# Layer 2's selective scan: four of sixteen states weighed by C through TensorE and ScalarE

## The edit

States 8, 10, 12 and 14 of every chunk but an image's last are turned: the scan writes to SBUF, TensorE transposes the state in eight blocks of 128x128 into PSUM, ScalarE copies it back to Q scaled by C (now one number for each partition), and TensorE adds it to the sum with the scaled block as weights and the identity as moving data. C is transposed once for each chunk (`turn_rows`, `copy_ct`). GpSimd weighs states 1, 4 and 7, VectorE the other nine. EARLY is dropped, and state 7 takes the PSUM buffers like the rest. Rows and steps of a chunk run one chunk ahead at states 0 to 3, Softplus at state 5.

```diff
-POOL_STATES = (1, 4, 7, 10, 13, 17, 20, 23, 26, 29)
+TURNED_STATES = (8, 10, 12, 14)
+POOL_STATES = (1, 4, 7, 17, 20, 23)
-                s.EARLY = take(w)
+                s.CT = [take(4 * 2 * SN) for _ in range(2)]
+            def is_turned(s, u):
+                return u % SN in TURNED_STATES and u // SN < KDIR * NCH - 1
 # TensorE
+            def turn_rows(g):
                 e.wait_ge(S2.rows_copied, g + 1)
                 if g:
                     e.wait_ge(S2.dt_made, 2 * g)
+                for t in range(4):
+                    r = nc.tensor.transpose(bank(6)[:, ch(t, 2 * SN)], S2.R[0:2 * SN, ch(t, P)], EYE[0:2 * SN, 0:2 * SN])
+                r.then_inc(S2.ct_made, 1)
+                def turn(u):
+                    e.wait_ge(S.scanned, u + 1)
+                    e.wait_ge(S.dt_made, 2 * (u // SN + 2))
+                    if S.turned_by(u - 1):
+                        e.wait_ge(S.scaled, S.turned_by(u - 1))
+                    for t in range(4):
+                        for h in range(2):
+                            r = nc.tensor.transpose(bank(6 + t // 2)[:, P * (2 * (t % 2) + h):P * (2 * (t % 2) + h + 1)],
+                                                    S.Q[u % 7][:, NT * h + P * t:NT * h + P * (t + 1)], EYE)
+                    r.then_inc(S.turned, 1)
+                def sum_turned(u):
+                    e.wait_ge(S.scaled, S.turned_by(u))
+                    for t in range(4):
+                        for h in range(2):
+                            r = mm(bank(h)[:, ch(t, P)], S.Q[u % 7][:, ch(2 * t + h, P)], EYE, False, u % SN == SN - 1 and t == 3)
+                    r.then_inc(S.summed, 1)
                 for u in range(S.units):
                     g, n = u // SN, u % SN
                     if g + 1 == KDIR * NCH:
                         project_z(n)
-                    if g + 2 < KDIR * NCH:
-                        if n == 11:
+                    if S.is_turned(u):
+                        turn(u)
+                    if u and S.is_turned(u - 1):
+                        sum_turned(u - 1)
+                    if g + 1 < KDIR * NCH:
+                        if n == 0:
                             for h in range(2):
-                                rows2(g + 2, h)
-                        if n == 13:
-                            for h in range(2):
-                                steps2(g + 2, h)
-                    S.wait_weighed(e, u)
...
+                                rows2(g + 1, h)
+                            turn_rows(g + 1)
+                            steps2(g + 1, 0)
+                        if n == 2:
+                            steps2(g + 1, 1)
+                    if not S.is_turned(u):
+                        sum_up(u)
 # ScalarE
+            def copy_ct(g):
+                e.wait_ge(S2.ct_made, g + 1)
+                act(S2.CT[g % 2], bank(6)[:, 0:4 * 2 * SN], ACT.Copy).then_inc(S2.ct_copied, 1)
+                def scale(u):
+                    g, n = u // SN, u % SN
+                    if S.of(u)[1] < NCH - 1:
+                        e.wait_ge(S.carried, S.carried_by(u))
+                    e.wait_ge(S.turned, S.turned_by(u))
+                    for t in range(4):
+                        r = act(S.Q[u % 7][:, ch(t, 2 * P)], bank(6 + t // 2)[:, ch(t % 2, 2 * P)], ACT.Copy,
+                                scale=S.CT[g % 2][:, 2 * SN * t + SN + n:2 * SN * t + SN + n + 1])
+                    r.then_inc(S.scaled, 1)
                 for u in range(S.units):
                     g, n = u // SN, u % SN
-                    if u + 1 < S.units and not S.early(u + 1):
+                    if u + 1 < S.units:
                         decays(u + 1)
-                    if u + 2 < S.units and S.early(u + 2):
-                        decays(u + 2)
+                    if n == 1 and g + 1 < KDIR * NCH:
+                        split2(g + 1)
                     if n == 2 and g:
                         take_y(g - 1)
                     if g + 1 < KDIR * NCH:
-                        if n == 6:
+                        if n == 5:
                             softplus2(g + 1)
...
+                    if g + 1 < KDIR * NCH and n == 3:
+                        copy_ct(g + 1)
                     if u + 2 < S.units and S.of(u + 2)[1]:
                         seam(u + 2)
+                    if u and S.is_turned(u - 1):
+                        scale(u - 1)
                     if S.of(u)[1] < NCH - 1:
                         carry(u)
 # VectorE
-                    a, b, first = S.EARLY if S.early(u) else S.long(u), S.Q[u % 7], 2 * n
-                    o = b if S.on_pool(u) else a
+                    a, b, first = S.long(u), S.Q[u % 7], 2 * n
+                    o = b if S.in_sbuf(u) else a
```

More of the change, by code:

```diff
@@ L286, in __init__ @@
                 s.prepared = sample_sem("s2_prepared")
+                s.ct_made = sample_sem("s2_ct_made")
+                s.ct_copied = sample_sem("s2_ct_copied")
+                s.turned = sample_sem("s2_turned")
+                s.scaled = sample_sem("s2_scaled")
                 s.seamed = sample_sem("s2_seamed")
@@ L308, in weighed_by_pool, with turned_by, in_sbuf @@
                 return sum(s.on_pool(v) for v in range(u + 1))
+            def is_turned(s, u):
+                return u % SN in TURNED_STATES and u // SN < KDIR * NCH - 1
+            def turned_by(s, u):
+                return sum(s.is_turned(v) for v in range(u + 1))
+            def in_sbuf(s, u):
+                return s.on_pool(u) or s.is_turned(u)
             def carried_by(s, u):
@@ L315, in wait_weighed @@
             def wait_weighed(s, e, u):
-                n = s.weighed_by_pool(u)
+                n, m = s.weighed_by_pool(u), s.turned_by(u)
                 if s.on_pool(u):
                     e.wait_ge(s.weighed_pool, n)
+                elif s.is_turned(u):
+                    e.wait_ge(s.scaled, m)
                 else:
-                    e.wait_ge(s.weighed_dve, u + 1 - n)
+                    e.wait_ge(s.weighed_dve, u + 1 - n - m)
             def banks(s, u):
@@ L338, in prepares @@
                 return sum(2 if v % NCH else 1 for v in range(g + 1))
-            def early(s, u):
-                return u % SN == 7
             def both(s, ap):
@@ L481, in spread_rows @@
                             for u in (2 * (i - 5), 2 * (i - 5) + 1):
-                                S.wait_weighed(e, u)
+                                if not S.is_turned(u):
+                                    S.wait_weighed(e, u)
                         load(S.CW, S.c_loaded, i - 1, SN)
@@ L488, in _ @@
                            h_reluV, spec_loaded]
-            past_layer2 = [S2.rows_ready, S2.rows_copied, S2.rows_stored, S2.dt_raw, S2.dt_made, S2.prepared, S2.seamed,
+            past_layer2 = [S2.rows_ready, S2.rows_copied, S2.rows_stored, S2.dt_raw, S2.dt_made, S2.ct_made, S2.ct_copied,
+                           S2.turned, S2.scaled, S2.prepared, S2.seamed,
                            S2.du_ready, S2.decay, S2.drive, S2.scanned, S2.carried, S2.weighed_dve, S2.weighed_pool,
@@ L886, in rows2 @@
                     .then_inc(S2.rows_ready, 1)
-            def steps2(g, h):
+            def turn_rows(g):
                 e.wait_ge(S2.rows_copied, g + 1)
@@ L892, in steps2 @@
                     e.wait_ge(S2.dt_made, 2 * g)
+                for t in range(4):
+                    r = nc.tensor.transpose(bank(6)[:, ch(t, 2 * SN)], S2.R[0:2 * SN, ch(t, P)], EYE[0:2 * SN, 0:2 * SN])
+                r.then_inc(S2.ct_made, 1)
+            def steps2(g, h):
+                if h:
+                    e.wait_ge(S2.ct_copied, g + 1)
                 at = P * (2 * (g // NCH) + h)
@@ L906, in project_z, with sum_up @@
                     mm(bank(6 + i % 2), WZS[:, ch(i % 2, P)], X[:, ch(i // 2)]).then_inc(z_proj, 1)
+                def turn(u):
[14 more added lines that the diff above has]
+                    r.then_inc(S.summed, 1)
+                def sum_up(u):
+                    n = u % SN
+                    S.wait_weighed(e, u)
+                    if n == 0 and u:
+                        e.wait_ge(S.y_taken, u // SN)
+                    for h in range(2):
+                        r = mm(bank(h), EYE, S.Q[u % 7][:, ch(h)], n == 0, n == SN - 1)
+                    r.then_inc(S.summed, 1)
                 for u in range(S.units):
@@ L955, in block2 @@
                     if j == 2:
+                        turn_rows(0)
                         for h in range(2):
                             steps2(0, h)
[L958 to L965, removed]
                 e.wait_ge(conv_act, NCH)
@@ L1330, in decays @@
                         e.wait_ge(S.prepared, S.prepares(u // SN))
-                    if u >= 2 and not S.early(u):
-                        if S.on_pool(u - 2):
+                    if u >= 2:
+                        if S.in_sbuf(u - 2):
                             e.wait_ge(S.scanned, u - 1)
@@ L1337, in decays @@
```

(19 more changed lines are left out.)

## The computation

```python
B, H, W, C = (16, 64, 64, 128)
D_INNER, D_STATE, DT_RANK, K = (256, 16, 8, 4)
x_dbl = jnp.einsum('bkdl,kcd->bkcl', xs, x_proj_w)
dts_r, Bs, Cs = (x_dbl[:, :, :R], x_dbl[:, :, R:R + N], x_dbl[:, :, R + N:])
dts = jnp.einsum('bkrl,kdr->bkdl', dts_r, dt_proj_w)
dt = jax.nn.softplus(dts + dt_proj_b[None, :, :, None])
A = -jnp.exp(A_logs).reshape(K, d, N)
def step(h, inp):
    dt_l, u_l, B_l, C_l = inp
    dA = jnp.exp(dt_l[..., None] * A)
    h = h * dA + (dt_l * u_l)[..., None] * B_l[:, :, None, :]
    y = jnp.einsum('bkdn,bkn->bkd', h, C_l)
    return (h, y)
```

## The kernel as it stood

| | before |
|---|---|
| median of 3 runs | 37586.58 us (37572.76 to 37595.86) |
| profiled execution | 37582.62 us, span 37580.6 us |
| VectorE busy | 32992.7 us, 88% |
| TensorE busy | 29584.0 us, 79% |
| GpSimd busy | 28494.3 us, 76% |
| ScalarE busy | 21764.5 us, 58% |
| mean granted TensorE clock | 0.893 |

### Its profile

The page is one execution under the profiler, slowest core; times in us unless marked ns, Lnnn a source line. Parts: engine busy times, 40 slices in busy tenths (PEclk is TensorE's granted clock), DMA queues, the critical chain, the costliest instruction groups (busy, mean ns, idle before and its releaser), DMA issues. The chain is left out here.

```text
span 37580.6 us, 277449 instructions
## 1 busy us (share of the span) xinstructions
PE 29584.0 (79%) x63588; PEld 12000.3 (32%) x63588; DVE 32992.7 (88%) x21843; ACT 21764.5 (58%) x42309; POOL 28494.3 (76%) x13116
## 2 busy tenths in 40 slices
PE   7787777877778777787777877778777787777877
PEld 3232332323323233232332322323223232232322
DVE  8979889798896988979889798897988979889798
ACT  5656656566565665656656565565655656556565
POOL 6949769497694976949769497694976949769497
PEclk9898988989889898898988989889898898988989
DMA  3424434243342443424434243342433424334243
GB/s 116 158 98 158 141 115 157 98 158 140 115 158 96 158 140 115 157 98 158 141 115 158 97 159 138 117 158 97 158 139 116 158 97 158 139 117 159 97 159 138
DMA packets 1387189, 5027.94 MB, mean 134 GB/s; under 512 B 164272, under 2 KB 165816, under 8 KB 1381440
## 3 DMA queue, kind: packets, MB, share of 16 engines
q1 hardware_dynamic: 1385536, 5010.20, 38.4%
HBM read 4938.25 MB, written 71.30 MB: 133 GB/s over the span
## 5 line engine op out<-in xcount | busy, mean ns | idle before, releaser
L700 PE MATMUL PS<-WORK,CST 128*128 128x512 f32 x31424 | 16936.3, 682 | 5563.8 <-POOL WORK L607 3492.3
L596 POOL TENSOR_TENSOR WORK<-WORK,XN 128x1024 f32<-128x1024 f32 x7024 | 16447.5, 2367 | 490.1 <-ACT BIG L1130 490.1
L700 PEld LDWEIGHTS PS<-WORK,CST 128*128 128x128 f32 x31424 | 6555.4, 217 | 15766.5 <-issue 10029.5
L1130 ACT ACTIVATE PS<-WORK,AN 128x512 f32<-128x512 f32 x16384 | 10652.1, 680 | 1588.4 <-DVE WORK L1702 612.9
L1695 DVE TENSOR_TENSOR_SCAN PS<-PS,HST,WORK 128x1024 f32<-128x1024 f32 x4224 | 9890.6, 2342 | 5.6 <-ACT PS L1130 5.4
L607 POOL TENSOR_TENSOR WORK<-WORK,CWIDE 128x1024 f32<-128x1024 f32 x1296 | 3052.9, 2356 | 1044.1 <-DVE WORK L1695 1044.1
L1130 ACT ACTIVATE WORK<-HST,WORK,AT 128x1 f32<-128x1 f32 x6144 | 2332.6, 380 | 2244.6 <-POOL WORK L596 2233.5
L1695 DVE TENSOR_TENSOR_SCAN WORK<-PS,HST,WORK 128x1024 f32<-128x1024 f32 x1536 | 3596.7, 2342 | 12.1 <-ACT PS L1130 12.0
L1130 ACT ACTIVATE HST<-PS 128x2 f32<-128x2 f32 x5600 | 935.8, 167 | 4462.4 <-DVE WORK L1702 3547.8
L1702 DVE TENSOR_TENSOR WORK<-PS,WORK 128x1024 f32<-128x1024 f32 x2624 | 3214.2, 1225 | 90.4
L700 PE MATMUL PS<-QLAST,CST 128*128 128x512 f32 x4672 | 2606.7, 686 | 841.0 <-POOL QLAST L607 570.2
(11 more groups left out here) (183 smaller groups left out, 33276.8 us busy)
## 6 DMA issues: line engine op xcount, KB each, us to landing
XN<-xbc_rows SPq DMA_DIRECT2D x4096, 512.0 KB, 3.8
WORK<-xbc_rows SPq DMA_DIRECT2D x2816, 512.0 KB, 4.7
CWIDE<-xbc_rows SPq DMA_DIRECT2D x2304, 512.0 KB, 3.9
BIG<-in_spec_dram SPq DMA_DIRECT2D x32, 2048.0 KB, 12.0
X<-in_x_dram SPq DMA_DIRECT2D x68, 512.0 KB, 3.7
xbc_rows<-L0S SPq DMA_DIRECT2D x512, 64.0 KB, 3.4
out_dram<-X SPq DMA_DIRECT2D x64, 512.0 KB, 4.5
xbc_rows<-WORK SPq DMA_DIRECT2D x128, 32.0 KB, 1.6
```

Of the source, the lines that this page charges most:

```text
L596: nc.gpsimd.tensor_tensor(S.both(S.Q[u % 7]), S.both(S.DU[u // SN % 2]), S.wide(S.BW, u).unsqueeze(1).to_broadcast([P, 2, NT]), MUL).then_ ...
L700: return nc.tensor.matmul(o, w, r, start=start, stop=stop)
L1130: return nc.scalar.activation(o, i, f, **k)
```

## Timing with the edit

The kernel now needs 1.3% less time.

The changed kernel takes 37113.75 us (37084.07 to 37122.2, four runs) against 37586.65 us: 0.9873 of the time before, with an interval of 0.9856 to 0.989. It is 473 us faster, where 1,750 to 1,800 us were forecast.

The account below looks back on a forecast made before the run. VectorE was taken to bound the layer 2 scan: 6.2 us saved per chunk (3.1 ms) less 2.7 us of stalls (1.35 ms) nets 3.5 us, 1.75 ms, giving 35,800 us, range 34,550 to 37,100.

Parts of the forecast that it names:

- VectorE sets the pace, and the change frees it of 6.2 us a chunk: Layer 2 scan: VectorE, busy 397.81 of 401 us, loses the slow scan and two weighings, 6.2 us per chunk, 3.1 ms.
- The absolute sums: VectorE's work per chunk of sixteen states in layer 2: 54.7 us before the change, 48.5 us after.
- The serial chain of transposes, scalings and two sums takes 6.4 us for a pair of states where VectorE needs 5.9: Turned states on TensorE and ScalarE: 6.4 us per pair against VectorE's 5.9 us, so TensorE falls behind further.
- All stalls together cost 2.7 us a chunk: Stall after the last turned state, including rows, Softplus and later sum start inside the first six: 2.7 us a chunk, 1.35 ms.
- Slower needs TensorE's half level in two of four pairs: Strongest way to slower: such pairs take about 10.9 us each, chunk 57.5 us, about 38,700 us; chance of slower 0.10.

## Review

### Why the prediction was right in its direction and wrong in its size

The main cause of the measured outcome: the change took 2,860 us of work off VectorE, and VectorE's idle time grew by 2,387 us, because decays that ScalarE writes came late. Ahead of layer 2's scans alone the idle time went from 369 to 2,781 us. ScalarE was late mostly because of the order in which TensorE and ScalarE took the new work, not because there was too much of it: with nothing but that order changed in three places the kernel took 35,416 us instead of 37,114. The second cause is that each chunk's rows are now made just before ScalarE needs them, and slowly in directions 1 and 3, where TensorE reads the image with a step: with nothing changed but that they are read in stored order the kernel took 36,517 us.

- *VectorE sets the pace, and the change frees it of 6.2 us a chunk: right, and a little too large.* Before, it was busy 53.05 of 53.43 us in a chunk of the even directions (0 and 2) and 53.59 of 53.97 us in the odd ones (1 and 3); after, 47.5 and 47.6 us. That is 5.5 to 6.0 us, 2,860 us in the whole program where 3.1 ms were forecast. The absolute sums (54.7 and 48.5 us, from mean durations) were 1.0 to 1.7 us too long, in part because successive instructions overlap by 0.05 to 0.1 us in the records.
- *The serial chain of transposes, scalings and two sums takes 6.4 us for a pair of states where VectorE needs 5.9: right in size.* The trace shows 6.36 us from one set of transposes to the next against 5.8 us of scans and weighing. With each sum moved one pair later, so that TensorE no longer waited for the scalings, the stalls of 0.57 us behind states 12 and 14 vanished and the kernel took 36,354 us.
- *All stalls together cost 2.7 us a chunk: the step that failed.* They measured 3.8 us in the even directions and 7.0 us in the odd ones, 5.4 us in the mean, twice the forecast. VectorE's idle time grew by 2,387 us where 1.35 ms were forecast; that is about four fifths of the miss of 1,314 us, and VectorE's smaller saving is most of the rest. The term was one number for four directions, with no sum behind it, and it was placed after the last turned state. Two costs were overlooked:
  - The largest single stall, 2.2 us in the even and 3.2 us in the odd directions, lies behind the second turned state, state 10. I saw that the pairs start late behind GpSimd's weighing of state 7. I did not see that ScalarE's program has a second wait for GpSimd there, ahead of the scaling: the instruction that adds the carried state into the drive of a later state (the seam). Putting the transposes of state 8 ahead of the sum of state 7 alone gave 36,507 us. Scaling ahead of the seam as well gave 35,876 us and left 0.25 us of the stall in the even directions, but 1.6 us in the odd ones, where TensorE comes to the transposes late with its own work.
  - The moved rows were counted as a part of the 2.7 us without their own price. In the odd directions TensorE reads the image with a step, and the four passes that make the rows take 3.60 us instead of 1.91. Before, they ran two states ahead of the copy that needs them; now ScalarE waits for them between two decays. With these passes reading in stored order the stall of 1.6 us behind state 2 was gone.
- *Slower needs TensorE's half level in two of four pairs: it did not come.* The granted clock rose from a mean of 0.893 to 0.941; from the scan of state 8 to the end of a chunk it was 0.99 in the even and 1.00 in the odd directions in the mean, nearly always the full level of 2.4 GHz, where it had been 0.85 and 0.88. What is left of the half level lies early in a chunk, outside the pairs: in one of direction 1 the granted clock fell to 0.50 for 6.8 us while TensorE waited for ScalarE, and the eight passes behind that took 6.47 us instead of 3.60. With no state turned it stayed at 0.892, so the rise came with the turned states. TensorE's idle spells of more than 2.5 us, about two a chunk before, are nearly gone. The time put on that case does not follow from its own chunk: 57.5 - 54.7 us, 496 times, on top of 37,587 us gives about 38,980 us and not 38,700.
- *What part of the change brought the gain* was taken together in the forecast. With no state turned, and GpSimd weighing five states as before, the kernel took 37,248 us: 337 of the 473 us come from the dropped SBUF decay with the moved rows, steps and Softplus, and 134 us from the turned states, which by VectorE's work alone should have brought about 2.4 us a chunk, 1.2 ms. So the direction came out right by a small rest of two large terms: in the odd directions the typical chunk became longer.

### What to carry to other kernels

When work moves from the engine that sets the pace to engines with free time, compute what each of their queues waits for, in program order, at the spot where the pace-setter needs them next; a busy share of 66% on ScalarE said nothing here, while one instruction ahead of another in its queue was worth 631 us. An operand made just before its use needs the time of its slowest form: take the price of each direction or stride separately, not the mean of a group. When several waits end together, removing one shows only the difference to the next, so remove them in combination before one is called cheap.

### What the runs showed of the hardware

- A scan of 1024 columns with its decay, drive and output in SBUF took 6.115 us in the mean before, beside GpSimd's multiplications of 2.36 us; with the decay in PSUM it took 2.34 us, whether it wrote to SBUF or PSUM. The Trainium skill, page "SBUF — State Buffer", section "SBUF: two separate sides", says that a VectorE instruction with two SBUF inputs and a GpSimd instruction that reads SBUF exclude each other from a shared pair of ports for the whole instruction. The trace agrees: of the 512 such scans 483 ended 2.15 us after the end of a multiplication on GpSimd, mostly the second one that they overlapped, and beside the other 29 a multiplication took 4.3 us instead of 2.36.
- A pass of a matmul of 512 columns took 0.90 us with moving data at a step of 64 float32 elements and 0.48 us in stored order (3.60 and 1.91 us for four, with a granted clock of 1.00 during both). The Trainium skill, page "SBUF — State Buffer", section "Door 1: The DMA port swizzle (why `[64,N]` ≈ `[32,N]`)", says that an access which crosses to a new line of 16 bytes pays a penalty. This step of 256 bytes puts every element on a line of its own, and the two times agree with it.
- Eight float32 transposes of 128x128 took 1.04 us, one pass each, while the eight float32 matmuls of 128 columns took 2.05 us, two passes each.
